# One pass of row-tiled attention scores, eight units in a software pipeline, and a maximum across partitions by TensorE

## The edit

Attention is rebuilt in eight units of 256 tokens. Scores are made once, in fp32, with tokens on the partitions: `scores` multiplies 32 rows (two heads) of the query block at a time with a block-diagonal key matrix, four row groups into four banks that form one tensor `pS4`, after a bf16 product that writes the mask. VectorE takes the maximum, subtracts it and later sums the exponents, each over 1,232 values per partition; ScalarE takes the exponent in one instruction; TensorE turns the exponents in ten chunks of 128 columns per tile of 128 tokens, and sixteen products per unit multiply them with a value matrix placed to match the turned rows. The sums are inverted before they are spread (16 values per tile). The DRAM scratch, the splitting in three parts, the second scores and the products with ones are gone. The work is ordered in steps with a lag for each piece, up to ten steps, through three shared banks; token loads come first in the DMA queue, and four loads are issued by ScalarE's queue. In the last stage the maximum across partitions goes through a TensorE product with the identity and a VectorE reduction, the clip is gone, and VectorE does all eight roundings ahead of the results.

```diff
+def chunk_at(j, o, n):
+    return (PAD * j + 2 * NK * o) // P + n
+def key_rows(j, o, par):
+    at, end = PAD * j + (2 * o + par) * NK, PAD * j + (2 * o + par + 1) * NK
+    first = chunk_at(j, o, 0)
+    while at < end:
+        stop = min(end, (at // P + 1) * P)
+        yield at // P - first, at % P, at - (end - NK), stop - at
+        at = stop
...
+        wb, pAV = [pS[0], pS[1], pW[0]], pW[1]
...
+            for j in range(JR):
+                for o in range(C):
+                    for par in range(2):
+                        h = 8 * o + 2 * j + par
+                        for n, row, k0, count in key_rows(j, o, par):
+                            sp.dma_start(vb[row:row + count, :, (2 * j + o) * 2 + n, par * DH:(par + 1) * DH],
+                                         v_sb[k0:k0 + count, :, h * DH:(h + 1) * DH]).then_inc(vb_in, 16)
+            sp.dma_start(wo_s, WoT.rearrange(chunks, c=C)).then_inc(wo_in, 16)
...
+            def exponents(T):
+                act.wait_ge(sub_ok, T + 1)
+                p = prob[:, T % 2, :].rearrange("p (j n) -> p j n", j=JR)[:, :, 0:BK]
+                a.activation(p, p, ACT.Exp).then_inc(exp_ok, 1)
+            def weights(T, n):
+                u, t, chunks = T // 2, T % 2, TURNS[n]
+                after(act, av_p, (u - 1) * 2 * JR)
+                take(("pt", T, n), probT[:, u % 2, chunks[0]:chunks[-1] + 1, t * P:(t + 1) * P],
+                     lambda w: w[:, 0:len(chunks) * P].rearrange("p (c q) -> p c q", c=len(chunks)))
+            def inverses(u):
+                after(act, norm_ok, u - 1)
+                take(("inv", u), flat(rT[:, u % 2, :, :]))
...
+            def peaks(T):
+                dve.wait_ge(s_p, (T + 1) * JR)
+                own.did(v.tensor_reduce(by_head(mx[:, T % 2, :]), heads(pS4[:, :, 0:BK]), X, ALU.max))
+            def shift(T):
+                own.settle()
+                if T == 0:
+                    dve.wait_ge(fill_ok, 2)
+                if T >= 2:
+                    for m in range(3):
+                        k, n = work["pt", T - 2, m]
+                        dve.wait_ge(work_p[k], n)
+                v.tensor_tensor(probability(T), heads(pS4[:, :, 0:BK]),
+                                by_head(mx[:, T % 2, :]).unsqueeze(3).to_broadcast([P, JR, HB, NK]),
+                                ALU.subtract).then_inc(sub_ok, 1)
+            def totals(T):
+                dve.wait_ge(exp_ok, T + 1)
+                own.did(v.tensor_reduce(by_head(sm[:, T % 2, :]), probability(T), X, ALU.add))
+            def invert(T):
+                own.settle()
+                after(dve, rfull_ok, T // 2 - 1)
+                v.reciprocal(rinv[:, T // 2 % 2, T % 2, :].rearrange("p (o j h) -> p j o h", o=C, j=JR),
+                             sm[:, T % 2, :].rearrange("p (j o h) -> p j o h", o=C, j=JR)).then_inc(rinv_ok, 1)
...
+            def weigh(u):
+                k, n = work["inv", u]
+                dve.wait_ge(work_out[k], n)
+                dve.wait_ge(av_p, (u + 1) * 2 * JR)
+                if u >= 2:
+                    k, n = work["wo", u - 2]
+                    dve.wait_ge(work_p[k], n)
+                v.tensor_tensor(oT[:, u % 2, :, :], pAV[:, :].rearrange("p (c q) -> p c q", c=C), rT[:, u % 2, :, :],
+                                ALU.mult).then_inc(norm_ok, 1)
...
+            for s in range(NU + 9):
+                if 0 <= s - 4 < NU:
+                    shift(2 * (s - 4))
+                if 1 <= s < NU:
+                    first_statistics(s)
+                if 0 <= s - 6 < NU:
+                    weigh(s - 6)
+                if 1 <= s - 1 < NU:
+                    normalize(s - 1)
+                if 0 <= s - 5 < NU:
+                    totals(2 * (s - 5) + 1)
+                if 0 <= s - 4 < NU:
+                    peaks(2 * (s - 4) + 1)
+                if 0 <= s - 8 < NU:
+                    second_statistics(s - 8)
+                if 0 <= s - 6 < NU:
+                    residual(s - 6)
+                if s - 6 == 1:
+                    constants()
+                if 0 <= s - 4 < NU:
+                    shift(2 * (s - 4) + 1)
+                if 0 <= s - 5 < NU:
+                    invert(2 * (s - 5) + 1)
+                if 0 <= s - 8 < NU:
+                    normalize_routing(s - 8)
+                if 0 <= s - 4 < NU:
+                    totals(2 * (s - 4))
+                if 0 <= s - 9 < NU:
+                    bias_logits(s - 9)
+                if 0 <= s - 3 < NU:
+                    peaks(2 * (s - 3))
+                if 0 <= s - 9 < NU:
+                    best(s - 9)
+                if 0 <= s - 4 < NU:
+                    invert(2 * (s - 4))
+                if 0 <= s - 9 < NU:
+                    choose(s - 9)
...
-            v.tensor_reduce(am[:, NU:NU + 1], am[:, 0:NU], X, ALU.max).then_inc(am_ok, 1)
-            dve.wait_ge(amax_ok, 1)
+            own.did(v.tensor_reduce(am[:, NU:NU + 1], am[:, 0:NU], X, ALU.max))
+            own.settle()
+            v.tensor_copy(am_row[:, :], am[:, NU:NU + 1].to_broadcast([P, P])).then_inc(am_ok, 1)
+            dve.wait_ge(amax_p, 1)
+            own.did(v.tensor_reduce(am[:, NU + 1:NU + 2], pW[0][:, 0:P], X, ALU.max))
+            own.settle()
             own.did(v.tensor_scalar(am[:, NU + 2:NU + 3], am[:, NU + 1:NU + 2], 1.0 / 127.0, EPS, ALU.mult, ALU.max))
             own.settle()
             v.reciprocal(am[:, NU + 3:NU + 4], am[:, NU + 2:NU + 3]).then_inc(scale_ok, 1)
             dve.wait_ge(s8_in, 32)
             dve.wait_ge(x4T_ok, NU)
             dve.wait_ge(scale_ok, 1)
-            for k in range(-2, NU + 2):
-                if k + 2 < NU:
-                    v.tensor_scalar(xn4T[:, k + 2, :], xn4T[:, k + 2, :], am[:, NU + 3:NU + 4], ROUND, ALU.mult,
-                                    ALU.add).then_inc(rnd_ok, 1)
-                if 0 <= k < NU:
-                    dve.wait_ge(sub_ok, k + 1)
-                    v.tensor_scalar(xqT[:, k, :], xqT[:, k, :], 127.0, -128.0, ALU.min, ALU.max).then_inc(xq_ok, 1)
-                if k - 2 in DVE_UNITS:
-                    n = DVE_UNITS.index(k - 2)
-                    y = y0[:, n % 2, :].rearrange("p (t d) -> p t d", t=2)
-                    dve.wait_ge(acc_p, k - 1)
-                    v.scalar_tensor_tensor(y, banks[(k - 2) % 4][:, :].rearrange("p (t d) -> p t d", t=2),
-                                           am[:, NU + 2:NU + 3], ws_s.unsqueeze(1).to_broadcast([P, 2, D]),
-                                           ALU.mult, ALU.mult).then_inc(y0_ok, 1)
-                    dve.wait_ge(y0_ok, n + 1)
-                    dve.wait_ge(badd_ok, k - 1)
-                    v.tensor_tensor(unit(k - 2), unit(k - 2), y, ALU.add).then_inc(out0_ok, 1)
+            for k in range(NU):
+                v.tensor_scalar(xn4T[:, k, :], xn4T[:, k, :], am[:, NU + 3:NU + 4], ROUND, ALU.mult,
+                                ALU.add).then_inc(rnd_ok, 1)
+            for n, k in enumerate(DVE_UNITS):
+                y = y0[:, n % 2, :].rearrange("p (t d) -> p t d", t=2)
+                dve.wait_ge(acc_p, k + 1)
+                v.scalar_tensor_tensor(y, banks[k % 4][:, :].rearrange("p (t d) -> p t d", t=2),
+                                       am[:, NU + 2:NU + 3], ws_s.unsqueeze(1).to_broadcast([P, 2, D]),
+                                       ALU.mult, ALU.mult).then_inc(y0_ok, 1)
+                dve.wait_ge(y0_ok, n + 1)
+                dve.wait_ge(badd_ok, k + 1)
+                v.tensor_tensor(unit(k), unit(k), y, ALU.add).then_inc(out0_ok, 1)
...
+            def scores(T):
+                u, t = T // 2, T % 2
+                b, cols = u // UB, slice(t * P, (t + 1) * P)
+                if t == 0:
+                    k, n = work["q", u]
+                    pe.wait_ge(work_out[k], n)
+                if T in (0, 2):
+                    pe.wait_ge(mask_ok, T // 2 + 1)
+                after(pe, sub_ok, T)
+                for j in range(JR):
+                    mm(pS4[:, j, 0:BK], mask_s[:, T * P:(T + 1) * P], neg_b[:, :], start=True, stop=False, skip_group_check=True)
+                for o in range(C):
+                    for j in range(JR):
+                        rows = slice(32 * j, 32 * j + 32)
+                        ins = mm(pS4[:, j, o * 2 * NK:(o + 1) * 2 * NK], qT[rows, u % 2, o, cols], kbd[rows, b, o, :],
+                                 start=False, stop=(o == C - 1), skip_group_check=True)
+                        if o == C - 1:
+                            ins.then_inc(s_p, 1)
+            def turn_weights(T, n):
+                pe.wait_ge(exp_ok, T + 1)
+                k, m = work["pt", T, n]
+                after(pe, work_out[k], m - 1)
+                for i, c in enumerate(TURNS[n]):
+                    ins = tp(wb[k][:, i * P:(i + 1) * P], prob[:, T % 2, c * P:(c + 1) * P], ident)
+                ins.then_inc(work_p[k], 1)
+            def turn_inverses(u):
+                k, n = work["inv", u]
```

(181 more changed lines are left out.)

889 lines of the change are left out of this document (330 added, 559 removed).

## What the kernel has to compute

```python
x = x + xattn(layernorm(x), ctx, mask, 16 heads)      # x: (2, 1024, 256), ctx: (2, 77, 256)
    # Q = xq Wq' + bq, K = ctx Wk' + bk, V = ctx Wv' + bv
    # scores = Q K' / 4, -inf where the mask is set; softmax over 77 keys; times V; times Wo' + bo
x = x + ffn(layernorm(x))
    # groups of 16 tokens; logits = group . controller (64 experts); perm = (logits == max over the group)
    # sel = the token chosen by each expert; relu(sel f1 + bias) f2; sent back to the chosen token by perm
x = x + layernorm(x) W1' + mean(ctx) W2' + b
x = x + quantized(layernorm(x))
    # x_scale = max(|x|) / 127 over everything; x_int8 = clip(round(x / x_scale), -128, 127)
    # out = (x_int8 . weight_int8') * x_scale * weight_scale + bias
```

## Where the time went without the edit

| what | before |
|---|---|
| median of 3 runs | 337.6 us (336.79 to 337.70) |
| the profiled execution's own time | 339.06 us |
| its span | 337.2 us, mean granted clock 0.896 of full speed |
| busy over the span: TensorE, VectorE, ScalarE, GpSimd | 278.7, 213.1, 140.2, 124.0 us |
| TensorE and VectorE busy in 0 to 20 us | 16.3, 10.7 us |
| in 20 to 50 us (granted clock 0.75) | 22.1, 18.1 us |
| in 50 to 90 us (0.81) | 35.7, 12.4 us |
| in 90 to 130 us (1.00) | 38.8, 30.6 us |
| in 130 to 170 us (1.00) | 38.5, 30.2 us |
| in 170 to 200 us (1.00) | 25.9, 21.7 us |
| in 200 to 225 us (0.80) | 18.2, 10.8 us |
| in 310 to 337 us (0.56) | 7.5, 16.7 us |
| normalizing 256 values per partition on VectorE (L712), statistics of 256 (L700) | 504, 417 ns each |
| reciprocal of 128 x 128 on VectorE (L764) | 32 of them, 945 ns each |

### One profiled run, no edit

One profiled execution on the slowest core, in us unless ns is written; L12 is line 12 of the kernel. 1 busy time (PEld: TensorE's weight loads), 2 busy tenths in 40 slices (PEclk: granted clock), 3 DMA queues, 4 the chain that ended last, 5 costly groups with the idle time before them and its releaser, 6 DMA issues. The chain is left out here.

```text
span 337.2 us, 5462 instructions
## 1 busy us (share of the span) xinstructions
PE 278.7 (83%) x1984; PEld 165.1 (49%) x1984; DVE 213.1 (63%) x475; ACT 140.2 (42%) x255; POOL 124.0 (37%) x152
## 2 busy tenths in 40 slices
PE   8697568799999999899999876689988999973330
PEld 3343244354335444554454354379986777651210
DVE  2848551123758969666946975422874799986494
ACT  1061203334552365456647534224776455511430
POOL 5611630906900232222331534400002578672084
PEclk9996955879999999999999997599999999987575
DMA  7729989913394333000000769300100000000015
GB/s 218 211 56 178 131 196 122 159 58 59 41 180 73 33 58 44 0 2 6 3 0 3 243 255 366 131 2 2 35 2 0 2 2 2 0 2 1 0 63 187
DMA packets 25056, 26.34 MB, mean 78 GB/s; under 512 B 7179, under 2 KB 23397, under 8 KB 24517
## 3 DMA queue, kind: packets, MB, share of 16 engines
q1 hardware_dynamic: 25029, 25.98, 34.4%
HBM read 20.30 MB, written 5.48 MB: 76 GB/s over the span
## 5 line engine op out<-in xcount | busy, mean ns | idle before, releaser
L741 DVE TENSOR_REDUCE mx<-pS 128x6 f32<-128x462 f32 (+1 forms) x48 | 25.9, 580 | 36.1 <-PE pS L1004 35.9
L569 ACT ACTIVATE arena<-pC 96x512 f32<-96x512 f32 x64 | 34.7, 591 | 31.3 <-PE pC L1029 31.3
L430 POOL TENSOR_SCALAR var<-mv 128x2 f32<-128x2 f32 (+1 forms) x28 | 6.9, 246 | 108.1 <-DVE mv L703 108.1
L712 DVE TENSOR_SCALAR arena<-xres,mv,rstd 128x256 f32<-128x256 f32 x64 | 29.1, 504 | 10.6 <-issue 5.3
L1037 PE MATMUL pO<-arena 96*32 96x512 f32 x128 | 34.5, 619 | 0.0
L1037 PE MATMUL pSum<-arena,ones_st 96*32 96x512 f32 x128 | 33.5, 604 | 0.0
L764 DVE RECIPROCAL arena<-arena 128x128 f32<-128x128 f32 x32 | 30.2, 945 | 2.8 <-ACT arena L643 2.0
L1028 PE MATMUL pC<-arena 99*96 99x512 bf16 x64 | 25.1, 392 | 1.8 <-DMA arena<-mT 0.9
L489 POOL TENSOR_TENSOR bd<-arena,cst 128x512 fp32r<-128x512 f32 x16 | 16.7, 1053 | 26.1 <-ACT arena L542 14.4
L700 DVE BATCH_NORM_STATS2 st<-xres 128x6 f32<-128x256 f32 x64 | 23.7, 417 | 3.8 <-DMA xres<-in_x 3.0
L542 ACT COPY arena<-pW 128x512 f32<-128x512 f32 (+1 forms) x24 | 12.2, 517 | 30.9 <-PE pW L976 19.6
(11 more groups left out here) (153 smaller groups left out, 576.8 us busy)
## 6 DMA issues: line engine op xcount, KB each, us to landing
arena<-qscr SPq DMA_DIRECT2D x48, 128.0 KB, 5.0
arena<-in_f SPq DMA_DIRECT2D x8, 512.0 KB, 7.5
arena<-in_f SPq DMA_DIRECT2D x4, 1024.0 KB, 7.9
qscr<-arena SPq DMA_DIRECT2D x8, 384.0 KB, 3.6
xres<-in_x SPq DMA_DIRECT2D x4, 512.0 KB, 6.8
out<-xres SPq DMA_DIRECT2D x8, 256.0 KB, 2.5
arena<-kscr SPq DMA_DIRECT2D x12, 38.5 KB, 5.8
sel<-in_WkT SPq DMA_DIRECT2D x1, 256.0 KB, 3.7
```

Of the source, the lines that this page charges most:

```text
L569: a.activation(pt[0:KP, G % 6, :], pC[G % 2][0:KP, :], ACT.Exp).then_inc(exp_ok, 1)
L712: ins = v.tensor_scalar(dst(t), xres[:, T + t, :], mv[:, n, t, 0:1], rstd[:, n, t:t + 1], ALU.subtract, ALU.mult)
L741: v.tensor_reduce(mx[:, t, h0:h0 + n], pS[piece % 2][:, 0:n * NK].rearrange("p (h k) -> p h k", h=n), X, ALU.max).then_inc(mx_ok, 1)
```

## A guess before measuring

TensorE's order and bank handoffs were taken to set the first stretch, with VectorE becoming TensorE's equal. From 337.6 us, 30 us before the expert layer and 7 us in the last stage gave about 301 us, range 284 to 319 us.

## Timing with the edit

The edit saved 18.7% of the run time.

The kernel after takes 274.3 us (median of 4 runs, 272.08 to 275.95) against 337.26 us for the kernel before on the same chip (4 runs): a ratio of 0.8129, 95% interval 0.8066 to 0.8192, 63 us less.

A forecast was written before the change was run, and what follows sets the result against it.

The forecast's parts named there:

- Eight units of attention with routing at 18 us each, and a thin tail of 28 us: Before the expert layer: after 20 us of first scores, these terms put its start near 192 us, 30 us earlier.
- TensorE's order and the handoffs set the first stretch: First 222.2 us, up to the expert layer: TensorE's order and handoffs through two banks set the length; 196 us TensorE work.
- first scores at 20 us: Start of the kernel: the first scores put at 20 us, ahead of the eight attention units.
- TensorE loses about 40 us and VectorE becomes its equal: Up to the expert layer: TensorE's load shrinks by about 40 us; VectorE, at 137 us in all, becomes its equal.
- 17 to 20 us per unit: TensorE's work in each of eight units, from products, transposes, scores and gathers; up to 155 us in all.
- Ten full 256-column products at 0.24 us: Part of TensorE's work per unit: ten full 256-column products, each priced at 0.24 us busy time.
- Scores of at most 6 us: Part of TensorE's work per unit: the scores take at most 6 us.
- The last stage gives 7 us: Last stage from 310.1 us: GpSimd reduction wait 4.9 to about 1.3 us, VectorE 4 us less without clip; about 7 us go.
- Shared score banks could stretch each step to 24 us: Attention steps: in-order waits between four engines, eight steps of 24 us, tail 40 us, about 345 us; slower at 0.05.

## Looking back

### Why the prediction was too high

**Main cause of the outcome.** The kernel fell from 337.3 to 274.3 us, and the largest part goes with scores that are made once and stay on the chip. With the second pass of scores and the trip of queries and keys through DRAM both left out of the kernel before, it took 298.4 us, 38.2 us less, and TensorE had 34 us less work ahead of the expert layer. Either alone gave little (12.0 us without the second pass, 5.2 us without the trip), since each hid the other: without the second pass, ScalarE and then TensorE waited for the trip, and TensorE came back at half clock for 30 us. The last stage gives 7.0 us, read between its start and the end of the two traces. The rest, about 18 us, goes with units of 256 tokens and the new order: the first maximum of the kernel after comes at 25.6 us, while the run with both left out had its first head product at 50.8 us; of that lead 9 us are given back before the expert layer (140.4 instead of 131.2 us). This last share is a remainder between kernels that differ in many things, and was not isolated. It is also net of the work that the kernel after does and that run did without, such as the maxima. Of it only the third shared bank was tested: with two shared banks instead of three the kernel after took 287.3 us, about 13 us more.

**"Eight units of attention with routing at 18 us each, and a thin tail of 28 us": the step that failed.** The total of VectorE was about right: 137 us forecast, 132.7 us measured. The sum then spent part of it twice. 18 us is the whole work of a unit, with its first normalization and its routing, and the start and the tail were added on top; but of the 132.7 us VectorE did 11.9 us before the first maximum and 28.0 us in the tail, and only 92.8 us, 11.6 us per unit, in the eight steps between. Only 4 of the 16 instructions that form the routing permutation ran by 122 us, so that this part of the routing of six of the eight units lies in the tail. Measured: the first maximum at 25.6 us (20 forecast for the first scores), eight steps in 96.4 us or 12.1 us each (144 us forecast), a tail of 44 us (28 forecast), in which the last value products run until 131.4 us. The terms make 166 us instead of 192 us, 26 us less, which is the miss of 27 us. The tail and the start were too short in the forecast, by 16 and 6 us, and hid part of the step's error of 48 us.

**"TensorE's order and the handoffs set the first stretch".** Borne out in part. With its value products cut to a quarter of their columns, TensorE had 22.5 us less work in the four blocks and the kernel took 325.45 us, 10.6 us less: about half of the work showed, and waits took up the rest. The early start was in the sum: first scores at 20 us were forecast, and they came at 24.0 us, where the kernel before had its first scores at 36.8 us and its first head product at 63.5 us.

**"TensorE loses about 40 us and VectorE becomes its equal".** It came so: 49.0 us less on TensorE, VectorE 1.7 us less, both 95 to 96% busy in the attention steps. With 19.0 us more work on VectorE (the sums over the exponents done twice) the kernel after took 288.1 us, with 15.0 us more on TensorE (the exponents turned twice) 287.8 us, 13.8 and 13.5 us more. The sum of 17 to 20 us per unit behind it came near in part by luck. "Ten full 256-column products at 0.24 us" took the price of one instruction, and each of these fp32 products is two: four of them took 1.89 us, so ten take about 4.7 us and not 2.4 us. "Scores of at most 6 us" was too high by about as much: the eight row-tiled fp32 products of a tile take 0.81 us and the mask 0.69 us, 3.0 us per unit.

**"The last stage gives 7 us".** It gave 7.0 us. From the last reduction of maxima to the scaling factor it was 5.0 us and is 1.8 us (253.77 to 255.60 us), 3.2 us less where 3.6 us were forecast. The other 3.8 us lie where the clip stood; some of it may also be the new order of VectorE's roundings, which was not tried apart.

**"Shared score banks could stretch each step to 24 us".** This did not come: the steps took 12.1 us, and VectorE waited 3.7 us in all for scores over the 16 tiles. Of that case only the long tail came, 44 us where it had 40.

### What to carry to other kernels

In a software pipeline, take an engine's total once: its length is total work plus fill, drain and waits, and not the number of steps times a full unit plus the drain again. When two things run side by side, such as a second pass and a trip through memory, undo them together as well as one by one: here 12.0 and 5.2 us alone became 38.2 us together. When two engines are both at 95% or more, most of each microsecond added to either shows, and so does one bank fewer.

### What the runs showed of the hardware

- Products on different 32-column groups run beside one another: two value products and two products with ones (eight instructions, 96 rows, 512 columns, fp32) took 1.05 us, and as long with those of ones at 16 columns. Eight products on 32-row groups (154 columns, fp32) took 0.81 us, while four products of 154 columns with 128 rows took 1.32 us at the same full clock: 3.3 times as many per time. The 32 instructions of sixteen value products on 32-column groups (128 rows, 256 columns, fp32) took 1.93 us, and eight instructions of that length at full width 1.89 us.
- The Trainium skill, page "TensorE: Matmul & The Clock Gate", section "Part 3: Packing small matmuls — row/col tiling", gives a measured speedup of 3.07 for four row tiles of 32 rows and 512 columns. The trace here is close to it, with about 3.3 at 154 columns.
- In the run with the second pass left out and the trip kept, TensorE had no work from 67.6 to 74.1 us. Its granted clock was full until 70 us, 0.50 from 71 us on (1.2 GHz), still 0.50 at 106 us although TensorE was busy all the time from 74 us on, and full from 108 us: over 30 us of work at half clock. After an earlier wait of 3.9 us in the same run it was 0.50 from 50 us and full again from 57 us. What makes the difference is not shown.
- The Trainium skill, page "TensorE: Matmul & The Clock Gate", section "HAM oscillation — how this bites in real kernels", tells of waits for DMA after which TensorE starts again at half rate, in its kernel with about 1.67 us at that rate after each. The run just told shows such a wait, through ScalarE, but more than 30 us at half clock behind it; here the measurement decides.
